# Layer 1 of a two-layer graph network: sums of pairs of tiles, a compared one-hot, and scores staged ahead

## The chip, the cores and the metric

The kernel runs on one core of a Trainium2 chip. The metric is the device time of one execution in microseconds (us); lower is better. Before the change it is 4877.37 us, the median of three runs (4875.9 to 4878.44).

## The reference

A graph of 6250 nodes with 256 features and 100000 directed edges, sorted by destination, goes through two layers. Each layer adds its output to its input and normalizes every node's row.

Layer 0 (a message network with a gated update) is not touched by the change, save for tables that its setup prepares. Layer 1 is an attention over the edges that enter a node, with 8 heads:

```python
s_u = x @ W_u.T + b_u            # [6250, 8]
s_v = x @ W_v.T                  # [6250, 8]
e = s_u[src] + s_v[dst]          # one score for an edge and a head
e = where(e >= 0, e, 0.2 * e)
m = segment_max(e, dst)          # over the edges into one node
e_exp = exp(e - m[dst])
denom = segment_sum(e_exp, dst)
msg = x.reshape(n, 32, 8)[src] * (e_exp / denom[dst])[:, None, :]
out = segment_sum(msg, dst).reshape(n, 256)
```

Then `x = layernorm(x + out)`. The sources of the edges are random, so their rows of x have to be gathered.

## The kernel before

**Tiles, blocks and groups.** The nodes lie in 49 blocks of 128. Layer 1 works on tiles of 128 edges. No tile holds edges of two blocks; a tile that would is listed twice, once for each block. `XT` is 832 tiles, 16 of them a group, 52 groups in all (`XG`). The setup phase (lines 700 to 751) works out on VectorE which block and which 128 edges each of the 832 tiles has, GpSimd gathers the rows of the edge lists with eight indirect DMAs, TensorE turns them, and the tables go to HBM (`lo_rows`, `flag_rows`, `keys`) and to SBUF (`srcX`, the sources). All of that is one serial piece between the projections of the setup and layer 0.

**One group in layer 1.** `body(g, r)` exists on each engine; r = g % 2 picks one of two sets of buffers. The engines run the same list of groups: two bodies written out, then a loop (`Fori`, line 1389) whose one pass holds two bodies, then two bodies written out. The order inside a body is the order of the code on each engine, and semaphores tie the engines together.

- GpSimd gathers for each tile the 128 rows of x (256 features and 8 source scores) into `feats[r]` (line 1439): 16 indirect DMAs a group. The gathers of group g+2 go into the buffer that group g frees. GpSimd waits for `index_ready` (the list of sources of group g+2, copied by `stage_index`, line 1544) and, for each quarter of the group, for the sums of group g in TensorE (`agg_done`).
- VectorE compares the node numbers with the partition number (`find_node`, line 1548): `onehot`, node by edge, bf16. It is one operation for 16 tiles and is made for group g+1 in body g.
- TensorE turns that one-hot for each tile (line 1468) and ScalarE copies it out in two halves as f32 `same`, edge by node (line 1523). TensorE also takes the destination score of each edge, the one-hot times the block's three bf16 parts of s_v from `table` (`dst_scores`, line 1476). The block's number comes from a packed word that the TensorE queue loads for every four tiles.
- VectorE adds the scores (lines 1604 to 1607), TensorE turns them, two scans give the running maxima within tiles (1614, 1615), the ends of tiles (1617) go through TensorE (1491), small scans carry the maxima over the group's tiles (1622 to 1634), TensorE spreads them (1496, 1498), two more scans give each edge its maximum (1642, 1643), TensorE turns it back (1502), VectorE subtracts (1655) and ScalarE takes the exponential (1537).
- VectorE multiplies the gathered rows with the weights in four quarters (line 1662). TensorE sums each tile over its edges, `same` times `feats`, into one of four PSUM banks (line 1510), and VectorE adds the bank to the block's rows of `acc` (`add_sums`, line 1557). There is one such addition for a tile. The quarters' additions run one quarter behind the multiplications; the last four tiles' additions of group g-1 lie inside body g, two after line 1617 and two after line 1634.
- `stage_index(g+2)` stands at the beginning of body g, ahead of the scores.

SyncE loads the node numbers (512 KB, spread to all partitions) and the flags of group g+2 when body g has read its own. Line 1591 clears `acc` before the first group. The output phase follows when the last addition is done.

Of the kernel before, what the change touches and what calls it, by code (L numbers as in the profile page):

```python
# [5 lines left out]
I32 = mybir.dt.int32  # L6
# [5 lines left out]
P = 128  # L12
# [19 lines left out]
XT = 832  # L32
# [11 lines left out]
XPACKED = XT // PACK  # L44
# [3 lines left out]
assert XT >= NT + NB - 1 and XT % (2 * GROUP) == 0 and XQ <= P and XQ % PACK == 0  # L48
# [117 lines left out]
def setup_phase(nc, K, D, A):  # L166
# [7 lines left out]
    with ExitStack() as st:  # L174
# [46 lines left out]
        column = m.sb("column", [P, P])  # L221
# [35 lines left out]
        xtile = m.sb("xtile", [XQ, XC])  # L257
        xtile_i = m.sb("xtile_i", [XQ, XC], I32)
# [228 lines left out]
        def _(pe):  # L487
# [85 lines left out]
            for c in range(XC):  # L573
                turn(xrows[:, c, P:2 * P], (psR if c < 4 else psK)[:, c % 4 * XQ:(c % 4 + 1) * XQ])
            turn(xkeys[:, :, :].rearrange("q k c -> q (k c)"), psX[0]).then_inc(answer, 1)

        @blk.vector
        def _(dve):
# [124 lines left out]
            def add_bias(i, j):  # L703
# [20 lines left out]
            link(nc.vector.tensor_copy(crossed[0][:, :], tiles_of[:, :]))  # L724
# [4 lines left out]
            link(nc.vector.tensor_tensor(offset[:, :], tiles_of[:, :], upto_block[:, :], ALU.subtract))  # L729
            link(nc.vector.tensor_tensor(offset[:, :], offset[:, :], begin_tile[:, 0:NB], ALU.add))  # L730
            link(nc.vector.tensor_reduce(xblock[:, :], xhot[:, :, :], AX.X, ALU.add))
            link(nc.vector.tensor_tensor(xhot[:, :, :], column[0:XQ, 0:NB].unsqueeze(1).to_broadcast([XQ, XC, NB]),
                                         xblock[:, :].unsqueeze(2).to_broadcast([XQ, XC, NB]), ALU.is_equal))
            link(nc.vector.tensor_tensor(xhot[:, :, :], xhot[:, :, :], offset[0:XQ, :].unsqueeze(1).to_broadcast([XQ, XC, NB]), ALU.mult))
            link(nc.vector.tensor_reduce(xtile[:, :], xhot[:, :, :], AX.X, ALU.add))
            link(nc.vector.tensor_tensor(xtile[:, :], xtile[:, :], xnum[0:XQ, :], ALU.add))
            nc.vector.tensor_scalar(xtile_i[:, :], xtile[:, :], float(NT - 1), None, ALU.min).then_inc(x_mapped, 1)
            nc.vector.tensor_scalar(xkeys[:, 0, :], xblock[:, :], float(NB - 1), None, ALU.min)
            link(nc.vector.tensor_scalar(xlow[:, :], xblock[:, :], float(P), None, ALU.mult))

            dve.wait_ge(gathered, 16 * (NB + 1 + XC))
            nc.vector.tensor_tensor(xkeys[:, 4, :], xrows[:, :, 3 * P - 1], xlow[:, :], ALU.subtract)
            nc.vector.tensor_reduce(xkeys[:, 1, :], xrows[:, :, 0:P], AX.X, ALU.min)
            nc.vector.tensor_reduce(xkeys[:, 2, :], xrows[:, :, 1:P], AX.X, ALU.min)
            link(nc.vector.tensor_copy(xkeys[:, 3, :], xrows[:, :, 0]))
            asked(10, nc.vector.tensor_tensor(xlo[:, :, :], xrows[:, :, 2 * P:3 * P], xlow[:, :].unsqueeze(2).to_broadcast([XQ, XC, P]),
                                              ALU.subtract))
            dve.sem_inc(x_keys_ready, 1)
            nc.vector.tensor_copy(xkeysT[:, :], psX[0][0:5 * XC, 0:XQ]).then_inc(x_keys_ready, 1)
            nc.vector.tensor_copy(K["srcX"][:, 0:4 * XQ], psR[:, 0:4 * XQ])  # L750
# [563 lines left out]
def layer1_phase(nc, K, D, A, O):  # L1314


    with ExitStack() as st:
        m = Mem(nc, st, "l1_")
        SETS = 2
        QUARTER = GROUP // 4  # L1320
        acc = O["acc"]
# [5 lines left out]
        same = [m.sb(f"same{r}", [P, GROUP, P]) for r in range(SETS)]  # L1327
        svrest = m.sb("svrest", [P, NB, NH])
        table = m.sb("table", [P, NB, NSPLIT * NH], BF16)
        score = m.sb("score", [P, GROUP, NH])  # L1330
# [4 lines left out]
        identb = m.sb("identb", [P, P], BF16)  # L1335
# [27 lines left out]
        psS = m.ps("psS", [P, HALF * P], BF16)  # L1363
        psV = m.ps("psV", [P, 512])
        psU = [m.ps(f"psU{q}", [P, 512]) for q in range(4)]
        keys_in, tables_ready = m.sem("keys_in"), m.sem("tables_ready")
# [3 lines left out]
        index_ready, onehot_ready = m.sem("index_ready"), m.sem("onehot_ready")  # L1370
        hot_turned, same_kept = m.sem("hot_turned"), m.sem("same_kept")
# [11 lines left out]
        def groups(engine, body):  # L1383

            body(0, 0, True, False)
            body(1, 1, False, False)
            with engine.Fori(1, XG // SETS - 1) as u:
                for r in range(SETS):  # L1390
                    body(u * SETS + r, r, False, False)
            body(XG - 2, 0, False, False)
            body(XG - 1, 1, False, True)

        def ahead(engine, body):


            with engine.Fori(0, XG // SETS - 1) as u:
                for r in range(SETS):
                    body(u * SETS + r, r)  # L1400

        def landed(g, r):

            return (g // SETS + 1) * 16 if isinstance(g, int) else (g - r) * (16 // SETS) + 16

        @block.sync
        def _(sp):
# [7 lines left out]

            for r in range(SETS):
                load_loc(r, slice(r * GROUP, (r + 1) * GROUP))
                load_flags(r, slice(r * GROUP, (r + 1) * GROUP))
            sp.dma_start(xblock[:, :], D["keys"][0:1, :]).then_inc(keys_in, 16)
# [12 lines left out]
            for r in range(SETS):  # L1432
                sp.wait_ge(loc_in[r], 16 * XG // SETS)
                sp.wait_ge(flags_in[r], 16 * XG // SETS)

        @block.gpsimd
        def _(pool):
# [9 lines left out]
            def body(g, r):  # L1447
                pool.wait_ge(index_ready, g + SETS + 1)
                for t in range(GROUP):
                    if t % QUARTER == 0:  # L1450
                        pool.wait_ge(agg_done, g * GROUP + (t + QUARTER))
# [4 lines left out]
            for r in range(SETS):  # L1456
                pool.wait_ge(gathered[r], 16 * XT // SETS)

        @block.tensor
        def _(pe):  # L1460
            def turn_onehot(g, half):
# [3 lines left out]
                if half or not (isinstance(g, int) and g == 0):  # L1465
                    pe.wait_ge(same_kept, g * 2 + half)
                for t in range(HALF):
# [372 lines left out]
```

## Time and profile before

| | |
|---|---|
| time, median of 3 runs | 4877.37 us |
| time of the profiled execution | 4875.13 us |
| span of its profile | 4873.4 us |
| layer 1, first to last operation | 3190.2 to 4790.0 us |
| busy: TensorE, VectorE, ScalarE, GpSimd | 68%, 45%, 19%, 67% |
| granted TensorE clock, mean | 0.808 of full speed |

The profiled execution took 4875.13 us, of which its span is 4873.4 us. Times below are counted from the start of the span. The page's slices show layer 1 as the last 13 of 40: TensorE at five to six tenths, VectorE at five, GpSimd at five, ScalarE nearly idle and the granted clock at six to seven tenths. No engine is busy all the time there. The chain that ended last, on the page, holds only the output phase, so layer 1 has to be read from its timeline. In a timeline row the columns are the start, the duration, the engine, the line, the operation with its output and inputs, how many were merged (x), and in brackets the idle time of the engine before it and what ended it.

### The profile page before, as it was taken

What the parts mean: (1) busy time and instruction counts of PE and PEld (TensorE: products, weight loads), DVE (VectorE), ACT (ScalarE), POOL (GpSimd) and SP (SyncE); (2) the same over time, 40 slices, a digit from 0 to 9 for tenths busy, and PEclk for the clock granted to TensorE, in tenths of its full rate; (3) what the DMA queues carried; (4) which work ended last, traced back from release to release, by engine and by line L of the source; (5) the groups of instructions that cost most, each with busy time, mean ns of one, the idle gap of its engine ahead of it and who ended that gap; (6) DMA issues with size and microseconds to landing.
All of it is one profiled execution on the core that took longest, in us unless ns stands there. A gap on an engine that the chain in (4) does not pass through costs nothing. (4 is left out here: it accounts for less than half of the span.)

```text
span 4873.4 us, 65180 instructions
## 1 busy us (share of the span) xinstructions
PE 3316.2 (68%) x14210; PEld 1960.5 (40%) x14211; DVE 2213.0 (45%) x5259; ACT 930.3 (19%) x2467; POOL 3264.5 (67%) x2900
## 2 busy tenths in 40 slices
PE   2748777778877777777778768845665555666552
PEld 1324444444444444444444435533333333333331
DVE  4543333323333333333333339955555555555555
ACT  0312222222222222222222223310000000000002
POOL 4348888888888888888888867665555555555553
PEclk8868898888888988988988989967666677666675
DMA  7877676666666666676676666653333333333331
GB/s 289 254 217 136 123 135 131 127 136 133 124 135 131 126 135 134 123 137 133 123 137 134 123 129 203 196 160 92 91 91 91 91 90 89 90 90 91 91 90 53
DMA packets 468487, 634.08 MB, mean 130 GB/s; under 512 B 172611, under 2 KB 364119, under 8 KB 464498
## 3 DMA queue, kind: packets, MB, share of 16 engines
q0 software_dynamic: 195712, 332.69, 35.7%
q1 hardware_dynamic: 245038, 252.99, 17.6%
q10 hardware_dynamic: 27588, 47.08, 2.9%
q14 instruction: 138, 1.13, 0.1%
q8 instruction: 11, 0.18, 0.0%
HBM read 439.87 MB, written 192.68 MB: 130 GB/s over the span
## 5 line engine op out<-in xcount | busy, mean ns | idle before, releaser
L910 POOL DMA_INDIRECT S<-l_msum,l_sink x784 | 1283.4, 1637 | 254.6 <-issue 212.6
L1439 POOL DMA_INDIRECT l_feats<-X_rows,l_gsrc x832 | 837.5, 1007 | 728.8 <-PE l_psU L1510 508.1
L893 POOL DMA_INDIRECT l_ga<-A_rows,l_gsrc x784 | 789.0, 1006 | 263.2 <-issue 164.6
L983 PE MATMUL l_psU<-l_hid,l_same 128*128 128x257 f32 x1568 | 584.7, 458 | 549.2 <-ACT l_hid L1019 548.4
L1510 PE MATMUL l_psU<-l_feats,l_same 128*128 128x264 f32 x1664 | 599.9, 495 | 180.7 <-DVE l_feats L1662 107.1
L956 PE MATMUL l_psC<-l_table,l_onehot 128*128 x4728 | 721.0, 294 | 0.0
L1023 ACT COPY l_msum<-l_psU 128x257 f32<-128x257 f32 x784 | 293.3, 374 | 1887.4 <-POOLq L909 1491.7
L949 PE MATMUL l_psC<-W1cT,l_attrT 64*128 64x256 f32 x1576 | 620.4, 477 | 13.1 <-DMA l_table<-B_rows 13.1
L956 PEld LDWEIGHTS l_psC<-l_table,l_onehot 128*128 128x128 bf16 x4728 | 423.4, 103 | 364.2 <-issue 304.5
L983 PEld LDWEIGHTS l_psU<-l_hid,l_same 128*128 128x128 f32 x1568 | 267.4, 214 | 678.4 <-ACT l_hid L1019 635.7
L1510 PEld LDWEIGHTS l_psU<-l_feats,l_same 128*128 128x128 f32 x1664 | 360.0, 238 | 414.3 <-DVE acc L1557 216.8
L1557 DVE TENSOR_TENSOR acc<-acc,l_psU 128x264 f32 x832 | 356.3, 428 | 289.4 <-PE l_psU L1510 164.5
L1097 DVE TENSOR_TENSOR l_hidden<-l_psG,bgate 128x256 f32<-128x256 f32 x147 | 62.5, 425 | 841.4 <-PE l_psG L998 841.4
L949 PEld LDWEIGHTS l_psC<-W1cT,l_attrT 64*128 64x128 f32 x1576 | 260.7, 207 | 267.9 <-issue 218.6
L1055 DVE TENSOR_SCALAR l_togo<-srcT,spare 128x8 f32 x98 | 27.9, 284 | 688.5 <-POOLq L909 688.5
L1019 ACT ACTIVATE l_hid<-l_ga 128x256 f32<-128x256 f32 x784 | 331.0, 422 | 0.0
L1072 DVE TENSOR_TENSOR l_ga<-l_ga,l_psC 128x256 f32<-128x256 f32 x784 | 308.7, 415 | 45.2 <-PE l_psC L956 21.1
L1523 ACT CAST l_same<-l_psS 128x1024 f32<-128x1024 bf16 x104 | 105.3, 1012 | 1028.3 <-PE l_psS L1468 911.4
L1662 DVE TENSOR_TENSOR l_feats<-l_feats 128x1024 f32<-128x1024 f32 x208 | 249.8, 1222 | 19.5 <-ACT l_feats L1537 19.5
L1476 PE MATMUL l_psV<-l_table,l_onehot 128*128 x832 | 160.4, 199 | 126.7 <-issue 117.6
L998 PE MATMUL l_psG<-WhhT,l_xgT 128*128 128x256 f32 x588 | 197.7, 421 | 0.0
L1046 DVE TENSOR_TENSOR l_same<-l_srcb,srcT 128x1024 f32<-128x1024 f32 x99 | 121.0, 1223 | 136.8 <-PE l_psU L983 136.8
(329 smaller groups left out, 3354.4 us busy)
## 6 DMA issues: line engine op xcount, KB each, us to landing
l_srcb<-src_rows SPq DMA_DIRECT2D x99, 512.0 KB, 4.7
S<-su_zeros ACTq DMA_DIRECT2D x24, 1156.5 KB, 8.4
l_locb<-lo_rows SPq DMA_DIRECT2D x52, 512.0 KB, 3.9
l_locb<-loc_rows SPq DMA_DIRECT2D x99, 256.0 KB, 5.8
nd_sums<-S SPq DMA_DIRECT2D x196, 128.5 KB, 2.2
l_attr<-in_edge_attr SPq DMA_DIRECT2D x98, 256.0 KB, 6.3
GH_rows<-l_hidden SPq DMA_DIRECT2D x49, 384.0 KB
nd_hidden<-GH_rows SPq DMA_DIRECT2D x49, 384.0 KB, 3.2
```

The lines of the kernel that those rows point to most:

```text
L893: pool.indirect_dma_start(ga[:, s, :], None, D["A"], bass.IndirectOffsetOnAxis(ap=gsrc[h][:, j % HALF:j % HALF + 1], axis=0)).then_inc(gat ...
L910: pool.indirect_dma_start(D[f"S{j % NTAB}"], bass.IndirectOffsetOnAxis(ap=sink[j // HALF][:, j % HALF:j % HALF + 1], axis=0), msum[:, j % ...
L949: nc.tensor.matmul(pc(j), attrT[j // 4 % 2][side, j % 4 // 2 * P:(j % 4 // 2 + 1) * P], K["W1cT"][side, :], start=True, stop=False)
L956: t = nc.tensor.matmul(pc(j), onehot[j // HALF % 2][:, w, j % HALF, :], flat(table[:, bass.ds(blocks[j % 4] + w, 1), n * H:(n + 1) * H]), ...
L983: nc.tensor.matmul(psU[j % 2][:, 0:UW], same[j // HALF][:, j % HALF, :], hid[:, j % RING, :], start=True, stop=True).then_inc(agg_done, 1)
L1019: nc.scalar.activation(hid[:, j % RING, 0:H], ga[:, j % SLOTS, :], ACT.Relu).then_inc(hid_ready, 1)
L1023: nc.scalar.copy(msum[:, j % RING, :], psU[j % 2][:, 0:UW]).then_inc(msum_ready, 1)
L1072: nc.vector.tensor_tensor(ga[:, s, :], ga[:, s, :], pc(j), ALU.add).then_inc(pre_ready, 1)
L1439: pool.indirect_dma_start(feats[r][:, t, :], None, D["X1"], bass.IndirectOffsetOnAxis(ap=gsrc[r][:, t:t + 1], axis=0)).then_inc(gathered[r ...
L1510: nc.tensor.matmul(psU[t % 4][:, 0:XW], same[r][:, t, :], feats[r][:, t, :], start=True, stop=True).then_inc(agg_done, 1)
L1557: nc.vector.tensor_tensor(rows, rows, psU[t % 4][:, 0:XW], ALU.add).then_inc(acc_done, 1)
L1662: nc.vector.tensor_tensor(f3, f3, w3, ALU.mult).then_inc(weighted, 1)
```

## The change

- **Pairs.** A block's tiles are now padded to an even number and stand in pairs, so that both tiles of a pair belong to one block. `XT` grows from 832 to 880 tiles, 52 to 55 groups. TensorE sums a pair into one PSUM bank (start on the first tile, stop on the second), and VectorE adds once for a pair: 8 additions a group, not 16. The packed words are one for four pairs.
- **The edge one-hot.** `same` comes from a VectorE comparison (`find_edge`: `column` against `loX`, both f32 in SBUF, 128x2048 for a group) in place of the 16 turns on TensorE and the two copies on ScalarE. It has one buffer. The setup makes `loX` by eight more turns.
- **Staged blocks.** ScalarE copies the s_v parts of the group's eight pairs into `window[r]`, two groups ahead, after it has made the weights. The matmuls of `dst_scores` read from there, at fixed addresses, without words, in two halves of a body.
- **Order.** The scores and local maxima of group g+1 (`take_scores`, `local_max`) follow the last additions of group g, at the end of body g. All of the group's additions are now in its own body. `stage_index(g+2)` comes after them, as the last operation of body g. `find_node(g+1)` is the first. The rescaling of `acc` comes after the subtraction. Layer 1 has a loop of 25 passes and three bodies written out behind it.
- **Setup.** It works out the padded places (an odd number of tiles is rounded up, tiles beyond a block's end get a number outside the block and a low flag), with two selections over the 49 blocks in place of one.

```diff
-XT = 832
+XT = 880
+PAIR = 2
-XPACKED = XT // PACK
+XPACKED = XT // (PAIR * PACK)
...
+            def choose(values, target):
+                link(nc.vector.tensor_tensor(xhot[:, :, :], column[0:XQ, 0:NB].unsqueeze(1).to_broadcast([XQ, XC, NB]),
+                                             xblock[:, :].unsqueeze(2).to_broadcast([XQ, XC, NB]), ALU.is_equal))
+                link(nc.vector.tensor_tensor(xhot[:, :, :], xhot[:, :, :], values[0:XQ, :].unsqueeze(1).to_broadcast([XQ, XC, NB]), ALU.mult))
+                link(nc.vector.tensor_reduce(target[:, :], xhot[:, :, :], AX.X, ALU.add))
+            choose(limits, xlimit)
+            choose(offset, xtile)
...
+            def find_edge(g):
+                nc.vector.tensor_tensor(same[:, :, :], K["column"][:, :].unsqueeze(1).to_broadcast([P, GROUP, P]),
+                                        K["loX"][:, bass.ds(g * GROUP, GROUP)].unsqueeze(2).to_broadcast([P, GROUP, P]),
+                                        ALU.is_equal).then_inc(same_ready, 1)
...
+            def stage_window(g, r):
+                for n in range(PAIRS):
+                    if n % PACK == 0:
+                        blocks = tile_blocks(nc, act, words, g * (PAIRS // PACK) + n // PACK)
+                    i = nc.scalar.copy(window[r][:, n, :], flat(table[:, bass.ds(blocks[n % PACK], 1), :]))
+                i.then_inc(window_ready, 1)
...
             # TensorE, body(g)
+                if not last:
+                    dst_scores(g + 1, 1 - r, 0)
                 pe.wait_ge(carries_ready, g + 1)
...
-                    dst_scores(g + 1)
+                    dst_scores(g + 1, 1 - r, 1)
...
+                    for t in range(n * PAIR, (n + 1) * PAIR):
+                        i = nc.tensor.matmul(psU[n % 4][:, 0:XW], same[:, t, :], feats[r][:, t, :],
+                                             start=(t % PAIR == 0), stop=(t % PAIR == PAIR - 1))
+                    i.then_inc(agg_done, 1)
+                if not last:
+                    turn_scores(g + 1, 1 - r)
+                    gather_ends(g + 1)
...
             # VectorE, body(g)
-                if not isinstance(g, int) or g < XG - SETS:
-                    stage_index(g + SETS, r)
...
                 if not first:
-                    add_sums(g - 1, (14, 15), blocks)
+                    dve.wait_ge(agg_done, g * PAIRS)
+                find_edge(g)
...
-                    if q >= 1:
-                        if q >= 2:
-                            blocks = tile_words(g, q - 1)
-                        add_sums(g, range((q - 1) * QUARTER, q * QUARTER), blocks)
+                    if q == 1 or q == 2:
+                        add_sums(g, (2 * q - 2, 2 * q - 1), blocks, first)
+                blocks = pair_words(g, 1)
+                add_sums(g, (4, 5, 6, 7), blocks)
+                if not last:
+                    take_scores(g + 1, 1 - r, c)
+                    local_max(g + 1, 1 - r, c)
+                if not isinstance(g, int) or g < XG - SETS:
+                    stage_index(g + SETS, r)
```

## Rows read from the trace of the kernel before

**Rows 1.** Groups of instructions, 3230 to 4770 us: count, busy, mean, idle before.
```profile
L1439 POOL DMA_INDIRECT l_feats<-X_rows,l_gsrc x803 | 808.1, 1006 | 713.3 <-PE l_psU L1510 508.1 <-issue 198.8 <-DVE l_gsrc L1544 6.4
...
L1662 DVE TENSOR_TENSOR l_feats<-l_feats 128x1024 f32<-128x1024 f32 x204 | 245.0, 1222 | 19.1 <-ACT l_feats L1537 19.1
```
**Rows 2.** Waits, same stretch: engine, operation, cause, total us, times, longest.
```profile
DVE l_gsrc L1544 <- issue: 120.1, 24, 5.4
```
**Rows 3.** Timeline of VectorE over one group of the loop, without a loop end.
```profile
4022.74 2.36 DVE L1662 TENSOR_TENSOR l_feats<-l_feats 128x1024 f32<-128x1024 f32 x2 [0.37 <-ACT l_feats L1537]
...
4026.49 0.43 DVE L1557 TENSOR_TENSOR acc<-acc,l_psU 128x264 f32 x1 [0.69 <-PE l_psU L1510]
...
4028.19 0.43 DVE L1557 TENSOR_TENSOR acc<-acc,l_psU 128x264 f32 x1 [0.40 <-PE l_psU L1510]
4028.54 1.22 DVE L1662 TENSOR_TENSOR l_feats<-l_feats 128x1024 f32<-128x1024 f32 x1
...
4032.23 1.22 DVE L1662 TENSOR_TENSOR l_feats<-l_feats 128x1024 f32<-128x1024 f32 x1
...
4035.61 0.43 DVE L1557 TENSOR_TENSOR acc<-acc,l_psU 128x264 f32 x1 [0.31 <-PE l_psU L1510]
...
4036.03 0.55 DVE L1604 TENSOR_REDUCE l_score<-l_psV 128x128 f32<-128x384 f32 x1
...
4038.72 0.19 DVE L1617 TENSOR_TENSOR l_ends<-l_tile_of,l_local 128x32 f32<-128x32 f32 x1
...
4040.95 0.13 DVE L1622 COPY l_forth<-l_forth 8x1 f32<-8x1 f32 x1
...
4042.56 0.22 DVE L1634 TENSOR_SCALAR l_drops<-ident,l_drop 8x8 f32<-8x8 f32 x1
...
4044.02 0.18 DVE L1639 TENSOR_TENSOR l_picked<-l_psM,l_tile_of 128x32 f32<-128x32 f32 x1
...
4044.98 0.48 DVE L1643 TENSOR_TENSOR_SCAN l_top<-l_flags,l_enter,l_run 128x128 f32<-128x128 f32 x1
...
4045.88 0.33 DVE L1649 TENSOR_SCALAR l_factor<-l_shrink,l_goes_on,l_stays 128x8 f32<-128x8 f32 x1 [0.42 <-issue]
...
4049.80 0.29 DVE L1655 TENSOR_TENSOR l_below<-l_score,l_psM 128x128 f32<-128x128 f32 x1 [2.93 <-PE l_psM L1502]
...
4050.46 2.36 DVE L1662 TENSOR_TENSOR l_feats<-l_feats 128x1024 f32<-128x1024 f32 x2 [0.38 <-ACT l_feats L1537]
```
**Rows 4.** Timeline: the first operation of VectorE behind an end of the loop.
```profile
4008.06 0.41 DVE L1544 CAST l_gsrc<-srcX 128x16 int32 x1 [5.09 <-issue]
```
**Rows 5.** Windows: length, busy (count) PE, PEld, DVE, ACT, POOL; granted clock, DMA share, GB/s.
```profile
4024.00:4028.00 4.00, 3.90 (x9) 3.09 (x10) 2.39 (x4) 0.00 (x0) 0.00 (x0) 0.50 0.00 0
4029.00:4034.00 5.00, 4.02 (x14) 1.89 (x13) 3.86 (x7) 0.00 (x0) 3.27 (x3) 1.00 0.18 43
```
**Rows 6.** Timeline of GpSimd: three gathers; the last two begin and end one group's 16.
```profile
4028.81 1.77 POOL L1439 DMA_INDIRECT l_feats<-X_rows,l_gsrc  x1 [12.75 <-PE l_psU L1510]
...
4423.67 1.78 POOL L1439 DMA_INDIRECT l_feats<-X_rows,l_gsrc  x1 [7.13 <-PE l_psU L1510]
...
4443.37 0.95 POOL L1439 DMA_INDIRECT l_feats<-X_rows,l_gsrc  x1 [0.30 <-issue]
```
**Rows 7.** Gathers of line 1439, 3240 to 4770 us, from issue to landing.
```profile
DMA to landing us min/median/max: 2.7/2.8/4.7
```
**Rows 8.** Timeline at the start of layer 0: a comparison and a gather.
```profile
299.65 1.22 DVE L1046 TENSOR_TENSOR l_same<-l_srcb,srcT 128x1024 f32<-128x1024 f32 x1
...
300.46 1.23 POOL L893 DMA_INDIRECT l_ga<-A_rows,l_gsrc  x1 [0.30 <-issue]
```
**Rows 9.** Timeline: the first multiplication and the last addition of layer 1.
```profile
3234.61 2.36 DVE L1662 TENSOR_TENSOR l_feats<-l_feats 128x1024 f32<-128x1024 f32 x2 [0.37 <-ACT l_feats L1537]
...
4789.58 0.43 DVE L1557 TENSOR_TENSOR acc<-acc,l_psU 128x264 f32 x1 [0.28 <-DVE acc L1557]
```
**Rows 10.** Timeline of the setup: one operation of a selection.
```profile
266.98 0.57 DVE L734 TENSOR_TENSOR su_xhot<-su_xhot,su_crossed 104x392 f32<-104x392 f32 x1
```

More of the change, by code:

```diff
@@ L1326, in layer1_phase @@
         onehot = m.sb("onehot", [P, GROUP, P], BF16)
-        same = [m.sb(f"same{r}", [P, GROUP, P]) for r in range(SETS)]
+        same = m.sb("same", [P, GROUP, P])
         svrest = m.sb("svrest", [P, NB, NH])
-        table = m.sb("table", [P, NB, NSPLIT * NH], BF16)
-        score = m.sb("score", [P, GROUP, NH])
+        table = m.sb("table", [P, NB, SVW], BF16)
+        window = [m.sb(f"window{r}", [P, PAIRS, SVW], BF16) for r in range(SETS)]
+        score = [m.sb(f"score{r}", [P, GROUP, NH]) for r in range(SETS)]
         below = m.sb("below", [P, GROUP, NH])
@@ L1492, in body @@
                                  start=True, stop=True).then_inc(ends_turned, 1)
+            dst_scores(0, 0, 0)
+            dst_scores(0, 0, 1)
+            turn_scores(0, 0)
+            gather_ends(0)
+            def body(g, r, first, last):
                 if not last:
-                    turn_onehot(g + 1, 1)
+                    dst_scores(g + 1, 1 - r, 0)
                 pe.wait_ge(carries_ready, g + 1)
@@ L1546, in find_node @@
             def find_node(g, r):
[L1547 removed]
+                dve.wait_ge(loc_in[r], landed(g, r, 16))
                 nc.vector.tensor_scalar(onehot[:, :, :], locb[r][:, :, :], K["winid"][:, 0:1], None, ALU.is_equal).then_inc(onehot_ready, 1)
[L1550 to L1557 removed]
@@ new lines, in add_sums, with pair_words @@
+            def add_sums(g, pairs, blocks, first=False):
+                for n in pairs:
+                    dve.wait_ge(agg_done, g * PAIRS + (n + 1))
+                    if n or not first:
+                        dve.wait_ge(acc_done, g * PAIRS + n)
+                    rows = flat(acc[:, bass.ds(blocks[n % PACK], 1), :])
+                    nc.vector.tensor_tensor(rows, rows, psU[n % 4][:, 0:XW], ALU.add).then_inc(acc_done, 1)
+            def pair_words(g, q):
+                return tile_blocks(nc, dve, words, g * (PAIRS // PACK) + q)
@@ L1671, in body @@
                 else:
-                    assert c.n == steps["every"]
+                    assert c.n == steps["every"] or last
             groups(dve, body)
-            add_sums(XG - 1, range(12, GROUP), tile_words(XG - 1, 3))
-            dve.wait_ge(acc_done, XT)
+            dve.wait_ge(acc_done, XT // PAIR)
 def output_phase(nc, K, D, A, O):
```

213 lines of the change are left out of this document (103 added, 110 removed).

## Prediction, made before the changed kernel was run

> **What bounds the kernel now.** I read the groups of layer 1 first, then the waits, then one group's timeline, last the gathers. The change touches layer 1 (3190 to 4790 us) and a piece of the setup. In layer 1 VectorE has a queue of some 40 operations a group and waits on TensorE and ScalarE between them; the reader is to see a chain that goes back and forth, with VectorE on nearly every second link. GpSimd beside it makes 16 gathers a group at 1.006 us and sits idle 713 us in all, mostly waiting for the sums (508) [rows 1]. VectorE never waits for a gather in the loop: the waits name none. What it waits for apart from the chain is the end of the loop: 120 us in 24 times, 23 of them about 5.2 us [rows 2, 4].
>
> One group without a loop end runs from the first weight multiplication at 4022.74 to the next at 4050.46, 27.72 us [rows 3]; with a loop end about 5.2 more [rows 4]. From the first multiplication of the first group (3234.61) to the end of the last addition (4790.01) 52 groups took 1555.4 us [rows 9]. So a group averages about 30.2 us.
>
> **The change part by part, on VectorE's path.** Counted from the first multiplication (0).
>
> *Sums.* The first two tiles after the start came at half clock: the additions of tiles 1 and 3 begin at 3.75 and 5.45 [rows 3], 0.85 us a tile; the granted clock is 0.50 there and 1.00 five us later [rows 5]. [...] New: pair 0 is added at 3.75, pair 1 at 5.45, the third multiplication begins at 5.8 as now [rows 3]. By 7.1 pairs 2 and 3 are summed; their additions end at 8.2 and the fourth multiplication runs 8.1 to 9.3 (now it begins at 9.49, behind four additions [rows 3]). Pairs 6 and 7 are four tiles behind it, 1.75 us, then 0.2 and 0.43: the last addition ends at 12.0. Now the twelfth ends at 13.30 (4036.04) and four more follow inside the next body [rows 3]. The bounds are 11.2 and 13.5 (TensorE's clock earlier or later by three tiles).
>
> *Scores and maxima.* From the reduction at 4036.03 to the end of the tile ends at 4038.91 are 2.88 us [rows 3]; the operations are the same, only moved. `stage_index` behind them 0.2.
>
> *The next body.* `find_node` 0.7, no cover needed for its answer. The small scans: 4040.95 to 4042.78, 1.83 [rows 3]. `find_edge`: a comparison of 1024 f32 elements with two SBUF inputs took 1.22 us [rows 8]; twice the elements at 1.07 more give 2.3 us, bounds 2.2 and 2.5. Now two additions stand there and cover TensorE's answer (the spread maxima are read at 4044.02, 1.24 behind 4042.78 [rows 3]); `find_edge` covers it too and adds 1.0. From the reading of them to the end of the second scan 1.44 (4044.02 to 4045.46) [rows 3]. `factor` and its word: an issue gap of 0.42 and 0.33 now [rows 3], with the word behind a wait 1.5; bounds 0.9 and 2.0. The subtraction now waits 2.93 us for TensorE, which is still making `dst_scores` with its words [rows 3]; with staged blocks and half of it done earlier that wait goes, and late next are `factor` and the word. Subtraction to multiplication 0.66 [rows 3].
>
> The path of one body: 12.0 + 2.9 + 0.2 + 0.7 + 1.8 + 2.3 + 1.4 + 1.5 + 0.7 = 23.5 us, and 28.7 with a loop end of 5.2 (bounds 3 and 7 for it, as the code on VectorE gets shorter). By this path alone a body without a loop end would save 4.2 us. ScalarE's 16 copies for two bodies (0.2 to 0.5 us each, 4 us a body with words) lie behind the weights, where it is idle; without that cover TensorE's scores would come up to 4 us late.
>
> *The gathers.* This is the step that I think decides. The list of sources of group g+2 was copied at the beginning of body g, and the gathers began with the first sums of body g; they had all of body g+1 too. Now it is copied as the last operation of body g, and the scores of group g+2 are taken at the end of body g+1. All 16 gathers have to be issued, land, and be followed by scores and maxima, between one `stage_index` and the next. On GpSimd nothing but these gathers is queued; behind VectorE's wait for them are the scores, the maxima, the next `stage_index` and with it the next gathers, so the delay is carried on at every body. The terms:
> - index to first gather 0.5 (estimate; bounds 0.3 and 0.8).
> - first to last issue: 19.70 us [rows 6]. Of this 0.83 is that the first took 1.78, not 0.95, and 0.07 a second small one; 15 steps of 1.25 remain, 18.8.
> - delay by VectorE. A gather that begins while VectorE runs an operation with two SBUF inputs lasts until that has ended, and 0.8 longer: begun at 4028.81 under the multiplication that ended at 4029.76, it took 1.77 [rows 3, 6]; begun at 300.46 under a comparison that ended at 300.87, it took 1.23 [rows 8]. Otherwise 0.95. Now only one multiplication a group meets a gather in this way, as GpSimd is idle during the first two. In the new order the gathers lie under the whole body. `find_edge`, 2.3 long, is met surely by a step of 1.25: its delay is 2.3 + 0.8 - 0.95 less up to 1.25, on average 1.5. Each of four multiplications (1.22 [rows 1]) is met in about 0.85 of cases and costs 0.55 then, 1.9 together; `find_node` 0.2. Sum 3.6, bounds 2.5 and 5.
> - landing 2.8 [rows 7].
> - scores, maxima, `stage_index`: 3.1.
>
> Sum 0.5 + 18.8 + 3.6 + 2.8 + 3.1 = 28.8 us for every body, against 23.5 (or 28.7 with a loop end) of the path. The gathers set the bodies without a loop end; with one, both are about equal.
>
> [...]
>
> **The sum.** Start: the words now stand ahead of the split of s_v (four operations of 0.57 kind [rows 10]), some 1.5 us more; the first body has `find_edge`, but its scores are cheaper, so the first multiplication stays at about 3234.6 and the first `stage_index` is done at 3249.7 (12.0 + 3.1). 53 bodies of 28.8: 1526.4. The rarer gaps between gathers (198.8 us of issue for some 630 gathers at 0.30 [rows 1, 6]) 8. Where a loop end and the gathers are about equal, the later of the two, 24 times 0.3: 7. The last body, 8.4 and 12.0: 20.4. End 4811.5, against 4790.0: +21.5. Setup, all on its serial path: a second selection, three operations of 0.6 (one is 0.57 [rows 10]), eight small ones 1.3, eight more turns 1.3, and a 1.22 copy [rows 8] ahead of the tables' DMAs, 5.6 together (bounds 3 and 9). Sum +27 us. Against the profiled execution (4875.1, 1.7 above its span) that is 4902; the median of the runs lies 2.2 above it: **4904 us**.
>
> A change of under 0.2% (10 us) cannot be told from none here.
>
> **The rivals.**
> - *Forecast: the gathers set the step at about 28.8.* For it: the places of `stage_index` and `take_scores`, and the two rows above. Against it: the delays were seen one a group so far. 4880 to 4945. Chance 0.6.
> - *The gathers fall beside VectorE's operations.* Five meetings become one or two, as a step of 1.25 can lock onto gaps. Step 25.2 to 26.2 without a loop end, 28.7 with one: 29 bodies less by 2.6 to 3.6 gives 75 to 105 less: 4800 to 4830, faster. For it: in layer 1 now, the fourth multiplication delays no gather. Against it: `find_edge` is longer than the step. It decides from a delay of 2.7 us down (0.9 less in 29 bodies takes the 27 us away). Chance 0.2, a part of it near no change.
> - *TensorE stays at half clock through the sums.* Fewer small matmuls between the sums, as the turns go. 16 tiles at 0.85 after 1.3: the last addition ends at 15.6, the path is 27.1 and 32.3 with a loop end: 24 x 3.5 = 84 more: 4988. Against it: the clock now rises 4 us into the sums, after a stretch at 0.50 [rows 5], and the sums still begin with eight tiles without a break. It would decide from about 12.1 on. Chance 0.05. [...]
> - *Another loop end.* 3 us gives nothing where the gathers bind (15 less at most); 7 us gives 24 x 1.6 = 38 more: 4942. Chance 0.15, spread about the forecast.
>
> **How the numbers follow.** From these: slower 0.64, same 0.13, faster 0.23. The range, 8 in 10: low 4830 (it takes in half of the second case), high 4955. The likeliest case's own is 4880 to 4945.
>
> **What would show it.** Right: VectorE's idle time at the score addition or reduction (line of `take_scores`) put down to the gathers, some 5 us in bodies without a loop end; GpSimd busy nearly without a break, gathers with a mean of about 1.2 us, one of 2 to 3 us under `find_edge`; period 28 to 30. The additions 440, the last at 12 us. Wrong: a period that alternates between 23 and 29, or VectorE idle elsewhere; TensorE at 0.50 for the whole of the sums.

## The result and the profile after

The changed kernel takes 4902.6 us (median of 8 runs) and the kernel before, beside it, 4875.7 (8 runs): a ratio of 1.0053, with a 95% interval of 1.0042 to 1.0064. So it is slower by 27 us, or 0.5%. Its profiled execution has a span of 4899.9 us.

Waits of the changed kernel, 3240 to 4800 us (engine, operation, cause: us in total, times, longest):

```profile
POOL l_feats L1466 <- DVE l_gsrc L1574: 321.4, 53, 16.9
DVE l_score L1589 <- DMA l_feats<-X_rows,l_gsrc: 316.8, 53, 7.5
...
DVE l_below L1688 <- PE l_psM L1523: 40.8, 53, 0.8
...
DVE l_onehot L1578 <- issue: 8.6, 24, 0.4
```

Before, GpSimd waited for sums and VectorE never for a gather [rows 1, 2]. Now each waits for the other, once in each of 53 bodies: VectorE for the gathers (line 1589, 6.0 us), GpSimd for the list that VectorE copies behind the scores (line 1574). Two engines that wait in turn, the same number of times, suggest a cycle; the runs below test it. The last two rows are gains: the subtraction waits 0.8 us for TensorE instead of 2.93 [rows 3], and the end of the loop costs 0.4 instead of 5.2 [rows 2].

The same stretch by groups of instructions (count, busy, mean ns, idle before):

```profile
L1466 POOL DMA_INDIRECT l_feats<-X_rows,l_gsrc x848 | 976.5, 1152 | 577.0 <-DVE l_gsrc L1574 321.4 <-issue 255.5
...
L1699 DVE TENSOR_TENSOR l_feats<-l_feats 128x1024 f32<-128x1024 f32 x216 | 259.2, 1221 | 4.1 <-DVE acc L1693 0.5 <-ACT l_feats L1564 0.4
L1611 DVE TENSOR_TENSOR acc<-acc,l_psU 128x264 f32 x432 | 184.9, 428 | 231.6 <-PE l_psU L1532 203.8 <-DVE acc L1611 23.5 <-issue 4.0
...
L1581 DVE TENSOR_TENSOR l_same<-column,loX 128x2048 f32<-128x2048 f32 x54 | 123.2, 2282 | 0.0
```

A gather now has a mean of 1152 ns, not 1006 [rows 1]. The additions are half as many.

One cycle on GpSimd in the changed kernel (timeline, whose columns are those of the rows of before):

```profile
4041.17 1.02 POOL L1466 DMA_INDIRECT l_feats<-X_rows,l_gsrc  x1 [5.90 <-DVE l_gsrc L1574]
4042.49 0.95 POOL L1466 DMA_INDIRECT l_feats<-X_rows,l_gsrc  x1 [0.30 <-issue]
4043.74 2.44 POOL L1466 DMA_INDIRECT l_feats<-X_rows,l_gsrc  x1 [0.30 <-issue]
...
4054.52 1.56 POOL L1466 DMA_INDIRECT l_feats<-X_rows,l_gsrc  x1 [0.30 <-issue]
4056.38 1.88 POOL L1466 DMA_INDIRECT l_feats<-X_rows,l_gsrc  x1 [0.30 <-issue]
```

and the same microseconds on VectorE:

```profile
4030.58 0.43 DVE L1611 TENSOR_TENSOR acc<-acc,l_psU 128x264 f32 x1 [0.41 <-PE l_psU L1532]
4037.27 0.56 DVE L1589 TENSOR_REDUCE l_score<-l_psV 128x128 f32<-128x384 f32 x1 [6.26 <-DMA l_feats<-X_rows,l_gsrc]
...
4040.09 0.17 DVE L1574 CAST l_gsrc<-srcX 128x16 int32 x1
...
4043.09 2.27 DVE L1581 TENSOR_TENSOR l_same<-column,loX 128x2048 f32<-128x2048 f32 x1
...
4048.41 2.36 DVE L1699 TENSOR_TENSOR l_feats<-l_feats 128x1024 f32<-128x1024 f32 x2
...
4054.05 1.22 DVE L1699 TENSOR_TENSOR l_feats<-l_feats 128x1024 f32<-128x1024 f32 x1
...
4056.22 1.22 DVE L1699 TENSOR_TENSOR l_feats<-l_feats 128x1024 f32<-128x1024 f32 x1
```

Laid side by side: the list is copied at 4040.09, the first gather begins 0.91 behind the copy's end, and the third, begun at 4043.74 while `find_edge` runs (4043.09 to 4045.36), lasts until 0.82 behind that operation's end. The gathers begun at 4054.52 and 4056.38 meet the multiplications of 4054.05 and 4056.22 in the same way.

Windows of the changed kernel over the start of the sums (columns as in [rows 5]):

```profile
4018.00:4022.00 4.00, 2.45 (x6) 1.92 (x7) 2.78 (x4) 1.60 (x9) 3.08 (x4) 0.50 0.76 237
4022.00:4026.00 4.00, 4.00 (x11) 3.09 (x10) 2.14 (x4) 0.00 (x0) 3.39 (x3) 0.53 0.39 101
4026.00:4030.00 4.00, 3.88 (x18) 2.96 (x17) 2.60 (x5) 0.00 (x0) 3.09 (x4) 1.00 0.31 81
```

TensorE begins the sums at a granted clock of 0.50 and has 1.00 from 4025.7 on, 7.6 us after the first multiplication (4018.19). Windows of 1 us put the rise 4.7 us after it in the next group (4048.41), and 5.6 us in the group of before [rows 3, 5]. So it varies from group to group, and in none of these three does the slow level last through the sums.

### The profile page after: what moved, and what is told of

It is laid out like the page before. It is cut to its first block and busy times, and to the rows that moved or that the text cites. A ratio compares the mean times of both kernels' runs of the same rounds, so it can differ in the third digit from the quotient of the medians.

```text
span 4899.9 us, 61408 instructions
## 1 busy us (share of the span) xinstructions
PE 3083.4 (63%) x13554; PEld 1895.4 (39%) x13555; DVE 2205.0 (45%) x5019; ACT 907.8 (19%) x2810; POOL 3436.1 (70%) x2948
## 5 line engine op out<-in xcount | busy, mean ns | idle before, releaser
L1466 POOL DMA_INDIRECT l_feats<-X_rows,l_gsrc x880 | 1010.4, 1148 | 593.4 <-DVE l_gsrc L1574 328.4
L1532 PE MATMUL l_psU<-l_feats,l_same 128*128 128x264 f32 x1760 | 553.2, 479 | 147.1 <-DVE l_feats L1699 129.9
L1532 PEld LDWEIGHTS l_psU<-l_feats,l_same 128*128 128x128 f32 x1760 | 411.5, 241 | 282.0 <-issue 190.6
L1122 DVE TENSOR_TENSOR l_hidden<-l_psG,bgate 128x256 f32<-128x256 f32 x147 | 62.4, 425 | 809.3 <-PE l_psG L1023 809.3
L1501 PE MATMUL l_psE<-ident,l_score 128*128 128x128 f32 x55 | 25.9, 471 | 427.5 <-DVE l_score L1592 427.5
L1611 DVE TENSOR_TENSOR acc<-acc,l_psU 128x264 f32 x440 | 188.3, 428 | 235.8 <-PE l_psU L1532 207.7
L1699 DVE TENSOR_TENSOR l_feats<-l_feats 128x1024 f32<-128x1024 f32 x220 | 264.0, 1221 | 4.2 <-DVE acc L1693 0.5
```

The source lines that it names most:

```text
L1466: pool.indirect_dma_start(feats[r][:, t, :], None, D["X1"], bass.IndirectOffsetOnAxis(ap=gsrc[r][:, t:t + 1], axis=0)).then_inc(gathered[r ...
L1532: i = nc.tensor.matmul(psU[n % 4][:, 0:XW], same[:, t, :], feats[r][:, t, :], start=(t % PAIR == 0), stop=(t % PAIR == PAIR - 1))
L1699: nc.vector.tensor_tensor(f3, f3, w3, ALU.mult).then_inc(weighted, 1)
```

## The experiments

The theory has three parts. The gathers set the step, because the copy of the list and the wait for the gathers both stand at the end of the body. Operations of VectorE with two inputs in SBUF make those gathers longer. What the change did to VectorE's own path is a gain that doesn't show, because VectorE waits for the gathers anyway. Main rivals: VectorE's path or another wait sets the step, and the lengthened gathers cost nothing.

Times beside a label are medians, and a ratio is to the kernel before, run beside it. A "step" is the time from the first multiplication of the first group to the end of the last addition, less 11.9 us for the last group's sums, divided by the 54 groups between: 28.98 us in the changed kernel ((4816.62 - 3239.95 - 11.9) / 54).

**The list first (e1_index_first).**

```diff
+                if not isinstance(g, int) or g < XG - SETS:
+                    stage_index(g + SETS, r)
                 if not last:
                     find_node(g + 1, 1 - r)
...
-                if not isinstance(g, int) or g < XG - SETS:
-                    stage_index(g + SETS, r)
```

> The changed kernel with one edit: `stage_index(g + 2)` is the first operation of body g, not its last. Theory (gathers bound by where their list is copied): the group's step in the changed kernel is 29.1 us, and 317 us of waits for gathers (6.0 a body) stand on VectorE. With the list a body earlier only two limits are left: VectorE's own path, 29.1 - 6.0 = 23.1 us, and GpSimd's 16 gathers back to back, 22.3 from first to last issue and 1.25 to the next, 23.5. So 53 x (29.1 - 23.5) = 297 us less, 4606 us; 4590 to 4650. Rival 1 (another wait takes the place: TensorE's sums at half clock, or the scores): a step of 27 or more, 4790 and up. Rival 2 (the loop end's stall of 5.2 us, which the gathers only hid, comes back): 23 x 5.2 = 120 more than the theory, 4725.

Measured: 4633.2 us, ratio 0.9503 (0.9487 to 0.9519). The order of one small copy, 0.17 us long, is worth 269 us, and the change without that slip would have been a gain of 5%. Waits of this kernel, 3240 to 4530 us:

```profile
POOL l_feats L1466 <- issue: 251.8, 779, 2.4
...
DVE l_score L1589 <- DMA l_feats<-X_rows,l_gsrc: 59.4, 42, 3.7
...
POOL l_feats L1466 <- PE l_psU L1532: 27.5, 71, 6.1
...
DVE l_gsrc L1574 <- issue: 8.2, 24, 0.4
```

GpSimd waits for nothing but its own issue and 27.5 us of sums: it makes gathers without a break, and the step is 24.0 us, 16 gathers with their delays. The 27 us by which it misses the expectation are there: the gathers of a group took 22.8 us from first to last, not 22.3, as they now lie under all of the body. Rival 2 fell: no 5 us at the loop's end came back.

**The list ahead of the scores (e2_index_ahead_of_scores).**

```diff
                 add_sums(g, (4, 5, 6, 7), blocks)
+                if not isinstance(g, int) or g < XG - SETS:
+                    stage_index(g + SETS, r)
                 if not last:
                     take_scores(g + 1, 1 - r, c)
                     local_max(g + 1, 1 - r, c)
-                if not isinstance(g, int) or g < XG - SETS:
-                    stage_index(g + SETS, r)
```

> The changed kernel with `stage_index(g + 2)` between the last addition of body g and `take_scores(g + 1)`, so ahead of the wait for the gathers and 3.1 us of scores, not behind them. Theory: the list of group g+2 no longer waits for the gathers of g+1, only for the body; list to landing is 0.9 + 22.3 + 2.9 = 26.1 us, and the reading of the scores is one body and 3 to 23 us of path later: two steps are 26.1 + 23.1 = 49.2, one 24.6 us. 53 x (29.1 - 24.6) = 238 less, 4665 us (4640 to 4700), some 60 above the kernel with the list first. Rival (the length of the gathers alone counts, not the wait between them): nothing or 3 us a body, 4740 to 4900.

Measured: 4672.6 us, ratio 0.9581 (0.9565 to 0.9597). So of the 269 us, 230 come from taking the copy out from behind the wait and the scores, and 39 from putting it ahead of the rest of the body too. Most of the cost is the cycle, in which the list waits for the gathers ahead of it.

**The edge one-hot once (e3_edge_once).**

```diff
-                pe.wait_ge(same_ready, g + 1)
+                pe.wait_ge(same_ready, 1)
...
-                if not first:
-                    dve.wait_ge(agg_done, g * PAIRS)
-                find_edge(g)
+                if first:
+                    find_edge(g)
```

> The changed kernel with the comparison `find_edge` made once, in the first body, and left out of the others (all groups then use the first group's one-hot, so the sums are not the reference's). Theory: on VectorE the 2.28 us disappear into the wait for the gathers; what remains is the delay that it gives one gather of each group, 1.29 us in the trace: 53 x 1.3 = 69 us less, 4834 us (4820 to 4850). Rival 1 (that delay is made up by the other gathers, or the next VectorE operation catches them instead): 0 to 20 less, 4883 to 4903. Rival 2 (VectorE's path sets the step, not the gathers): 53 x 2.28 = 121 less, 4782.

Measured: 4829.5 us, ratio 0.9906 (0.9890 to 0.9923): 73 us below the changed kernel. The gathers' first to last issue fell from 22.28 to 20.99 us a group, 1.29, just what the one long gather had cost. The gain is neither nothing nor the operation's own 2.28 us a group (121 in all): `find_edge` cost time by holding up GpSimd, while on its own engine it lay in a wait.

**The late list in the kernel before (e4_before_late_index).**

```diff
-                if not isinstance(g, int) or g < XG - SETS:
-                    stage_index(g + SETS, r)
                 dve.wait_ge(sv_done, g + 1)
...
+                if not isinstance(g, int) or g < XG - SETS:
+                    stage_index(g + SETS, r)
                 if first:
                     steps["first"] = c.n
```

> The kernel before with `stage_index(g + 2)` moved from the start of body g to its end; its scores stay at the start of the body. Theory: the list has then one whole body (27.7 us, 33 with a loop end) until its scores are read; 0.9 to the first gather, 18.8 of issue, 2 to 3 of delays and 2.9 of landing are 25 us, so VectorE waits for nothing, and the time stays within 5 us of before (4871 to 4881). Only the list and the wait for the gathers together, both at the end of the body, make the slowdown. Rival (the late list alone is what costs): 1 to 5 us a body, 50 to 270 more.

Measured: 4885.9 us, ratio 1.0017 (1.0008 to 1.0027). The late list alone costs 11 us, against the 27 of the whole change and the 269 of the same placement there. That is 6 more than I allowed. In the profiled executions 6.0 of 13.4 us lie ahead of the first multiplication (3240.62 against 3234.61), which the edit hardly touches, and 7.4 behind it; I didn't find in which operation those are. The two placements do harm together.

**One input in PSUM (e5_psum_inputs and e6_index_first_psum).** In the changed kernel, and in the one with the list first:

```diff
+        psC = m.ps("psC", [P, 512])
+        column_ps = psC[:, 0:P]
+        weights = psC[:, P:2 * P].rearrange("p (t h) -> p t h", h=NH)
...
-                nc.vector.tensor_tensor(same[:, :, :], K["column"][:, :].unsqueeze(1).to_broadcast([P, GROUP, P]),
+                nc.vector.tensor_tensor(same[:, :, :], column_ps.unsqueeze(1).to_broadcast([P, GROUP, P]),
...
-                nc.scalar.activation(feats[r][:, :, H:XW], below[:, :, :], ACT.Exp).then_inc(weights_ready, 1)
+                nc.scalar.activation(weights, below[:, :, :], ACT.Exp).then_inc(weights_ready, 1)
+                nc.scalar.activation(feats[r][:, :, H:XW], below[:, :, :], ACT.Exp).then_inc(weights_kept, 1)
...
-                    w3 = f[:, :, H:XW].unsqueeze(2).to_broadcast([P, QUARTER, H // NH, NH])
+                    w3 = weights[:, q * QUARTER:(q + 1) * QUARTER, :].unsqueeze(2).to_broadcast([P, QUARTER, H // NH, NH])
```

> The changed kernel, but the two operations that read two tensors from SBUF read one of them from PSUM: the column numbers of `find_edge` are copied there once, and ScalarE writes the weights there for the four multiplications (and a second time, by a second exponential, into `feats` for the sums). Nothing is moved or left out. Theory (two SBUF inputs on VectorE hold up GpSimd's gathers): the delays of 1.29 us a group under `find_edge` and 1.94 under the multiplications go, no gather is longer than about 1.1 us, and the group's step falls from 29.1 to 25.9: 53 x 3.2 = 171 less, 4732 us (4700 to 4760). Rival 1 (a busy VectorE delays gathers whatever it reads): the same delays, 4903. Rival 2 (operations with a PSUM input run slower by more than they free): the time stays or rises, 4900 to 4950.

> The kernel with the list first (e1_index_first, 4633 us, in which GpSimd makes gathers without a break: a step of 24.05 us against 16 x 1.25 = 20.0 without delays) with the same two operations reading from PSUM. Theory: GpSimd falls to some 20.3 us a group and VectorE's path sets the step; it is e1's step less its waits for gathers (59.4 us in 42 of 53 bodies, 1.1 each), 22.9: 53 x 1.1 = 60 less, 4574 us (4555 to 4600). Rival (the gathers are not delayed by what VectorE reads): 4633.

Measured: e5 4730.9 us, ratio 0.9692 (0.9676 to 0.9708), 172 below the changed kernel (176 by the ratios). Its groups, 3240 to 4640 us:

```profile
L1470 POOL DMA_INDIRECT l_feats<-X_rows,l_gsrc x848 | 804.3, 948 | 576.4 <-DVE l_gsrc L1580 320.9 <-issue 255.5
...
L1595 DVE TENSOR_REDUCE l_score<-l_psV 128x128 f32<-128x384 f32 x54 | 30.1, 557 | 139.2 <-DMA l_feats<-X_rows,l_gsrc 139.2
```

As many gathers, 948 ns each instead of 1152; 848 of them by 0.204 are 173 us, all of the gain as far as it can be told. The operations themselves take as long as before (1215 ns for a multiplication, 2290 for the comparison). So what VectorE reads decides, not that it is busy. For the comparison and the multiplications it is the second tensor in SBUF that counts. Two SBUF tensors are not needed in every case: in e5, too, 26 gathers begin under `find_node`, whose one input tensor is bf16, and last until 0.82 us behind its end (begun at 4006.05 under 4005.50 + 0.75, it took 1.02). That operation takes 0.75 us, so this costs next to nothing here, and it was not tried by itself.

e6 took 4586.0 us, ratio 0.9389 (0.9374 to 0.9405), the fastest here: 6.1% below the kernel before. VectorE waits for no gather in it. Its step is 23.0 us, against the 22.9 expected of VectorE's path; its first multiplication is 7.8 us later than in e1 (3249.51 against 3241.76), and with the 0.1 us a body that makes about the 12 us by which it misses. Most of that later start lies ahead of layer 1, where profiled executions differ by such amounts: e2 and e3, whose code ahead of layer 1 is the same, have 3244.39 and 3233.94.

**What became of the loop's end (e7_pad40, e8_pad74, e9_pad150, e10_before_fixed_blocks, e11_pe_pad114, e12_pad74_shifted).** The stall of 5.2 us at each end of the loop [rows 2, 4] was foreseen to go on, and it went. With it went most of the transfers of instructions. The page of the kernel before (queue, kind: packets, MB, share):

```profile
q14 instruction: 138, 1.13, 0.1%
```

and that of the changed kernel:

```profile
q14 instruction: 23, 0.19, 0.0%
```

That is 115 packets less. The loop of before has 24 passes, so VectorE returns to its start 23 times, and 23 of the waits of [rows 2] are long: five packets of 8 KB for each. The kernel with the list first lets a stall be seen, as no wait for gathers hides it. Waits that are long satisfied were added to it, 40, 74 or 150 a body:

```diff
+                if not isinstance(g, int):
+                    for k in range(74):
+                        dve.wait_ge(keys_in, 80)
                 dve.wait_ge(weights_ready, g + 1)
```

> The kernel with the list first, with 40 more waits that are long satisfied in each body of VectorE's loop, ahead of the wait for the weights; two of them fit in one instruction, so the loop's code grows from 193 to 233 instructions, short of the 266 of before. Theory (the stall of 5.2 us at the loop's end comes with the size of VectorE's loop code): between the sizes with (266) and without (193) the stall, so the trace says on which side 233 lies; without a stall only the waits' own time, 20 instructions by at most 0.1 us, partly hidden behind ScalarE: 4633 to 4740. Rival (the stall came from something else in the loop before): no stall here or at 267.

> As e7_pad40 with 74 waits, 37 instructions: VectorE's loop code has 267 instructions, as many as before the change (266). Theory: the stall is back, 23 times about 5 us put down to issue at the first operation of a loop pass, and the instruction queue moves some 138 packets, not 23: 115 to 120 us, and up to 90 more for the waits themselves: 4740 to 4850. Rival: no stall, 23 packets, 4633 to 4720.

> The kernel with the list first and 150 satisfied waits in each body of VectorE's loop: its code has 343 instructions, against 267 (no stall, 24 packets of instructions) and 266 in the kernel before (stall, 138 packets). Theory A (a size of loop code above which it is fetched anew at each pass, and waits count for less of it than the instructions they replace): the stall of some 5 us comes back 23 times, with 100 packets or more, 4752 plus 38 x 0.09 x 53 = 181 for the waits, plus 115: 5050. Theory B (number of instructions has nothing to do with it): no stall, 24 packets, 4930.

In the kernel before, `tile_words` was left without its load inside the loop:

```diff
-                return tile_blocks(nc, dve, words, g * (GROUP // PACK) + q)
+                return [0] * PACK if not isinstance(g, int) else tile_blocks(nc, dve, words, g * (GROUP // PACK) + q)
```

> The kernel before with VectorE adding every tile of the loop into block 0: its loads and unpacking of the packed block numbers are left out of the loop (the sums are not the reference's), and its loop code falls from 266 to 202 instructions; order, waits and operations stay. Theory (the stall comes with what the code of VectorE's own loop holds: size, or the loads of words and the arithmetic on them): the 23 stalls go, with most of the 138 packets: 115 us less, and up to 1 us a body (53) less for gaps behind the loads: 4710 to 4765. Rival (TensorE's loop, 217 instructions and untouched here, or the loop's place, is the cause): the stall stays, 4820 to 4875.

And TensorE's loop was lengthened:

```diff
+                if not isinstance(g, int):
+                    for k in range(114):
+                        pe.wait_ge(onehot_ready, 1)
                 if not last:
                     turn_scores(g + 1, 1 - r)
```

> The kernel with the list first and 114 satisfied waits in each body of TensorE's loop, ahead of the transpose of the scores, where TensorE waits 3.4 us a body for VectorE: its loop code grows from 103 to 217 instructions, as many as before the change. Theory (only VectorE's own loop code matters for its stall): no stall on VectorE, 24 packets or a few more on TensorE's account; the waits take 57 x 0.03 to 0.09 us, of which 3.4 a body are hidden: 4633 to 4725. Rival (the engines' loops share what holds their code, or TensorE's is the one that no longer fits): 5 us gaps 23 times on TensorE or VectorE and 60 packets or more.

Last, e8 with 40 waits more, once, ahead of the loop, so that its loop is unchanged and lies further on:

```diff
             dve.sem_inc(table_split, 1)
+            for k in range(40):
+                dve.wait_ge(keys_in, 80)
```

> The kernel of e8_pad74 (267 instructions in VectorE's loop, no stall, 24 packets of instructions, 4752 us) with 40 more satisfied waits ahead of the loop, once: 20 instructions that move the same loop from place 819 to 1086 in VectorE's program to 839 to 1106. The kernel before has its loop at 839 to 1105 and stalls; of the others, those that end at 1086 or earlier don't, the one that ends at 1162 does. Theory (where the loop lies decides, with its length: it stalls when its end lies in a further block of code than its start and the next): the stall comes back with the loop itself unchanged, 22 to 24 times 3 to 5 us, about 140 packets: 4752 + 2 + 65 to 120 = 4820 to 4875 us. Rival 1 (only how much code, or which instructions, the loop has): no stall, 24 packets, 4754. Rival 2 (chance in the fetching): a stall in some passes only.

| kernel | us | VectorE's loop, first to last place | packets | stall at the loop's end |
|---|---|---|---|---|
| before | 4875.7 | 839 to 1105 | 138 | 5.2 us |
| e4 | 4885.9 | 840 to 1107 | 138 | 5.1 us |
| changed | 4902.6 | 819 to 1012 | 23 | none |
| e10 | 4628.8 | 838 to 1040 | 22 | none |
| e1, e11 (TensorE's loop padded) | 4633.2, 4704.2 | 819 to 1012 | 23 | none |
| e7 | 4664.9 | 819 to 1052 | 24 | none |
| e8 | 4752.5 | 819 to 1086 | 24 | none |
| e9 | 5008.5 | 819 to 1162 | 144 | 2.9 us |
| e12 | 4875.9 | 839 to 1106 | 145 | 3.1 us, and 2.6 at the next operation |

(A place is the number of the instruction in VectorE's program, counted there and not in a trace. "None" leaves the usual gap of 0.35 us. The loops of e9 and e12 go back 24 times, with 120 and 121 packets more than e8's: five for each again.)

What one pass of the loop runs the traces show too: 266 instructions of VectorE before, 202 in e10, and 193, 233, 267 and 343 in e1, e7, e8 and e9. The pages of e1, e7, e8, e9 and e11 count 61408, 62408, 63258, 65158 and 64258 instructions in all. Over e1 that is 20, 37, 75 and 57 more in each of 50 bodies, for 40, 74, 150 and 114 waits, so two of these waits take one instruction. The page of e12 has 20 more than that of e8, 63278, for its 40 waits ahead of the loop.

By the waits' own time e7 and e11 came out within their ranges. The theory of e8 failed: no stall at 267 instructions. In e9 the stall came back, but shorter than the 5 us said, and the time is 42 us under the 5050. e12 came out at the upper edge of its range. Waits of e8, 3240 to 4800 us:

```profile
DVE l_feats L1704 <- issue: 166.5, 50, 3.3
DVE l_gsrc L1574 <- issue: 8.5, 24, 0.4
```

and of e12, same stretch:

```profile
DVE l_feats L1706 <- issue: 168.3, 50, 3.4
DVE l_gsrc L1574 <- issue: 74.3, 24, 3.4
DVE l_onehot L1578 <- issue: 62.4, 25, 2.9
```

The first row of each is the added waits' own time, the same in both. The second and third are the stall: 74.3 + 62.4 - 8.5 = 128 us, for a kernel that is 123 slower, with a loop of the same 267 instructions put 20 places further. So rival 1 of e12 fell (how much code it is, and which, does not alone decide), and so did the size by itself: 267 without it, 266 with it. In e11, whose TensorE loop is as long as that of before, no stall came: TensorE's idle time there is 4.2 us in each of 50 bodies, which is the 57 added instructions of waits. All the rows fit a rule by the end alone: the loops that end at 1105 or later stall, those that end at 1086 or earlier don't. No run put a shorter loop that far on, so whether the start and the length count beside the end is open, and the blocks of code in the theory of e12 were a supposition of the author's that no run shows. So it is shown that the place decides; by what mechanism is not. The stall of e12 comes in two pieces, before and behind the first operation of the pass, 74.3 and 62.4 us in all.

e10 missed its expectation by 80 us and more: 4628.8 us, ratio 0.9497 (0.9468 to 0.9526), 247 below before. The stall explains about 115. The waits put down to issue ahead of the additions and of `factor` fell from 76 us to 3, where 53 at most were expected. And the additions of one quarter lie closer together in VectorE's timeline:

```profile
3971.43 2.36 DVE L1662 TENSOR_TENSOR l_feats<-l_feats 128x1024 f32<-128x1024 f32 x2 [0.38 <-ACT l_feats L1537]
...
3978.05 2.02 DVE L1557 TENSOR_TENSOR acc<-acc,l_psU 128x264 f32<-128x264 f32 x4
3979.99 1.22 DVE L1662 TENSOR_TENSOR l_feats<-l_feats 128x1024 f32<-128x1024 f32 x1
3981.13 2.02 DVE L1557 TENSOR_TENSOR acc<-acc,l_psU 128x264 f32<-128x264 f32 x4
```

Four additions to a fixed block take 2.02 us, one every 0.53 ((2.02 - 0.43) / 3), and end 1.94 us behind the multiplication ahead of them (3979.99 + 1.22 to 3981.13 + 2.02). To a block whose address comes from a register they ended 2.6 us behind it (4032.23 + 1.22 to 4035.61 + 0.43 [rows 3]). Its group is 25.4 us long (3971.43 to 3996.80), against 27.72 [rows 3]. How the rest divides between the loads and the addresses no run separates.

## Why the prediction was right

The mechanism came as foreseen: the gathers set the step, with the list behind the scores and gathers made longer by VectorE's two-input operations (e1, e2, e5). The profiled execution was put at 4902 and took 4901.7 (span 4899.9). That it came so close is luck. Over 53 bodies the index term was 22 us too small, the delays 21 too large, and 7 us booked for loop ends never came; the other terms make up the difference. Either of the two large ones alone would have moved the time by some 20 us, still inside the range given. The terms came out as follows.

- *Index to first gather*: 0.92 us on average, and 0.5 was said. It lies outside the bounds of 0.3 and 0.8. The estimate had no row of its own.
- *Issue without delays*: 18.8; e5, where nothing delays, has 19.07 with its rarer gaps. *Delays*: 3.6 said, 3.2 measured; found by meeting in the trace, `find_edge` 1.29 (1.5 said) and the multiplications 1.90 (1.9), `find_node` next to nothing (0.2). The rarer gaps come every seventh group, seven times some 1.9 beyond the usual 0.30, 13 us over the layer (8 said). First to last issue 22.28 in all. *Landing*: 2.89 (2.8). *Scores, maxima, list*: 3.0 (3.1).
- *The step*: 28.8 said; from the list of body 0 (3255.25) to that of body 52 (4768.03) it is 1512.8 / 52 = 29.09, where the gaps (0.15 a body) and the spread of 7 us (0.13) were booked apart from the 28.8.
- *The start*: first multiplication at 3234.6 and the setup's 5.6, so 3240.2; measured 3239.95. That agreement is luck as well: layer 0's first gather stands 7.3 us later than before (302.61 against 295.35), not 5.6, and the place of the first multiplication differs by 10 us between e2 and e3. *The end*: 4811.5 + 5.6 = 4817.1; measured 4816.62.

One step failed, almost without touching the sum: the loop's end, said to last 3 to 7 us and gone (0.4). The path with it, 28.7, was said to be as long as the gathers, which is why its going away changed nothing. Had the list been first, as in e1, that mistake would have been worth 120 us. VectorE's path alone was given as 23.5 and measured as 23.0 in e6, where nothing else is waited for: the sums took 12.2 us on average in the changed kernel, 11.6 to 12.8 (12.0 said), and from the end of the second scan to the subtraction 0.96 us passed (4016.50 to 4017.46), where 1.5 was said for `factor` and its word. The 1.75 us said for four tiles of the sums at full clock had no row: the changed kernel's matmuls of line 1532, two for a tile, begin 0.44 us apart at a clock of 0.50 (4020 to 4025) and 0.22 apart at 1.00 (4026 to 4028), so four tiles take 1.76 us there. `find_edge` took 2.28, as twice the elements of a 1.22 us comparison cost 1.06 more (1.07 said).

The rival by which the gathers fall beside VectorE's operations had the right price, as its step of 25.2 to 26.2 is e5's 25.7, but it did not happen: 53 of 55 comparisons and 212 of 220 multiplications had a gather begin under them. The starts of gathers are 1.25 us apart and a multiplication lasts 1.22, so nearly every one is met, more often than the 0.85 of cases in the sum. The rival with TensorE at half clock through the sums did not come: the granted clock is 1.00 by 4026.

## What to carry to other kernels

Before moving a wait in an in-order queue, write down what stands behind it: a copy of 0.17 us behind a wait for gathers closed a cycle and cost 269 us, more than all that the change had gained. Look in the waits for two engines that wait for each other equally often; that is the sign of a cycle, and here putting the producer's copy ahead of the consumer's wait opened it. Where GpSimd issues gathers on the critical path, try VectorE's long two-input operations with one operand in PSUM, even a constant one: here a gather fell from 1152 to 948 ns and the operations took no longer (1215 and 2290 ns against 1221 and 2282).

## What was not expected of the hardware

- The place of a loop in VectorE's program changed the time by 123 us (4752.5 to 4875.9) with the loop itself unchanged; the packets of the instruction queue (24 to 145) give it away.
- A satisfied wait is not free: 37 instructions of two waits each took 3.3 us on VectorE (e8), 0.09 each, and 57 on TensorE 4.2 us (e11), 0.07 each.
- Additions to an address from a register came about 0.75 us apart (kernel before), to a fixed address 0.53 (e10), the operation itself being 0.43 in both.
- Once in 112 gathers of layer 1 GpSimd pauses for some 2.2 us between two of them; the seven pauses of the changed kernel come evenly, about 203 us apart. Their cause wasn't tried.
